# The last batch's eight expert units: four pairs of units, or two rounds of four

### What does this kernel compute?

```python
x = layernorm(x + attn(x))          # attn: forward and backward scan, joined by one projection
# mixture of experts on x
logits = einsum("btd,ed->bte", X, routing_W) + expert_bias
activation = sqrt(softplus(logits))
top_vals, top_idx = top_k(activation, 2)
combine = sum(one_hot(top_idx, 8) * top_vals[..., None], axis=-2)
hdn = silu(einsum("nd,edh->enh", Xf, rW1) + rb1[:, None, :])     # h = 128, 8 experts
y = einsum("enh,ehd->end", hdn, rW2) + rb2[:, None, :]
routed = einsum("ne,end->nd", combine, y)
shared = silu(X @ sW1 + sb1) @ sW2 + sb2
x = layernorm(x + shared + routed)
```

### What does the change do?

The eight units run in two rounds of four, (chunks 1 and 2), then (chunks 0 and 3). There are eight buffer sets, laid over memory of the scan that is no longer used, each with a PSUM bank of its own; hid and the small arrays are shared by unit n and unit n + 4. A table of phases (start, up, mix, down, end) gives the order of the rounds, and each engine goes, within a phase, through groups of steps for four units by turns. The loads of round 0 and of w1 and w2 are issued during the last window; the loads of round 1 are issued once round 0's first norm has read its own; all stores come behind the loads in the queue.

```diff
+ROUNDS = ((1, 2), (0, 3))
+TAIL = ((0, "start"), (0, "up"), (1, "start"), (0, "mix"), (0, "down"), (1, "up"), (0, "end"),
+        (1, "mix"), (1, "down"), (1, "end"))
+TAIL_PE = {"start": (("tr",),), "up": (("lg",), ("up0",), ("up1",), ("up2",), ("up3",), ("up4",)),
+           "mix": (("ct",), ("cb0",), ("cb1",), ("cb2",), ("cb3",)), "down": (("dn0", "dn1", "dn2", "dn3", "dn4"),),
+           "end": ()}
+TAIL_ACT = {"start": (("n0", "n1"), ("xt",)),
+            "up": (("h0", "h1"), ("h2", "h3"), ("h4", "h5"), ("sp",), ("h6", "h7"), ("h8",)),
+            "mix": (("ct",), ("SH",)), "down": (), "end": (("n2", "n3"),)}
+TAIL_DVE = {"start": (("b0", "b1", "v0", "v1"),), "up": (("lg",), ("q1", "q2", "q3", "q4", "q5", "q6", "q7")),
+            "mix": (("m0",), ("m1",), ("m2",), ("m3",)), "down": (("s2",),), "end": (("b2", "b3", "v2", "v3"),)}
+TAIL_POOL = {"start": (("a1", "a2"), ("g1", "e1", "r1", "k1")), "up": (("p1", "p2"),), "mix": (), "down": (),
+             "end": (("g2", "e2", "r2", "k2"),)}
+def tail_order(phases):
+
+    for r, phase in TAIL:
+        for group in phases[phase]:
+            for k in range(4):
+                for name in group:
+                    yield 4 * r + k, name
...
+        tail_large = [fw[:, 0:2048], fw[:, 2048:4096], flat[2](dt[:, :, :]), flat[2](b_rows[:, 0, :, :]),
+                      *[spare[:, 2048 * k:2048 * (k + 1)] for k in range(4)]]
+        tail_hid = [flat[2](h[:, :, :]), flat[2](p[:, :, :]), flat[3](xc[:, :, :, :]), flat[3](zs[:, :, :, :])]
+        tail_small = flat[2](u_pool[:, :, :])
+        tail_mb = [mb, fb, y, u_vec, *b_ps, *da_pool]
+        hid_size = EALL * UNIT
+        tail_sets = [ExpertSet(1 + n, carve(tail_large[n], *LARGE), carve(tail_hid[n % 4], (EALL, UNIT))[0],
+                               carve(tail_small[:, small_size * (n % 4):small_size * (n % 4 + 1)], *SMALL),
+                               tail_hid[n % 4][0:EALL, hid_size:hid_size + UNIT], tail_mb[n]) for n in range(8)]
+        w2_tail = set0.hid
...
+        units = [Window(None, d, BATCH, c, tail=4 * r + 2 * k + d)
+                 for r in range(2) for k, c in enumerate(ROUNDS[r]) for d in range(2)]
...
             def rest_of_it():
-                unit_store(neighbour(Window(NCHUNK, 0), -1))
-                last = Window(NCHUNK, 0)
+                last, gone = Window(NCHUNK, 0), neighbour(Window(NCHUNK, 0), -1)
+                for q in s_store:
+                    sp.wait_ge(q, gone.at(q, 32, -1))
+                sp.wait_ge(s_fw, gone.at(s_fw, 16))
+                sp.wait_ge(s_scan, last.at(s_scan, STEPS, -2))
+                for win in units[0:4]:
+                    fetch(win)
+                sp.wait_ge(set0.m_pe, gone.unit(set0.m_pe, MPE_AT["dn4"]))
+                sp.dma_start(wbuf[:, :], a["w1"]).then_inc(s_wt, 16)
+                sp.dma_start(w2_tail[:, :, :], a["w2"].rearrange("p (e m) -> p e m", e=EALL)).then_inc(s_wt, 16)
+                unit_store(gone)
...
                 for q in s_store:
                     sp.wait_ge(q, last.at(q, 32))
-                sp.wait_ge(set0.m_pe, Window(NCHUNK, 0).unit(set0.m_pe, MPE_AT["dn4"], -1))
                 sp.wait_ge(s_scan, last.at(s_scan, STEPS, -1))
-                sp.dma_start(wbuf[:, :], a["w1"]).then_inc(s_wt, 16)
-                sp.dma_start(w2_tail, a["w2"].rearrange("p (e m) -> p e m", e=EALL)).then_inc(s_wt, 16)
-
-                def one(pair):
-                    for win in pair:
-                        sp.wait_ge(win.x.m_act, win.unit(win.x.m_act, MACT_AT["n1"], -1))
-                        settle(sp)
-                        sp.wait_ge(win.x.m_pe, win.unit(win.x.m_pe, MPE_AT["up4"], -1))
-                        settle(sp)
-                        fetch(win)
-                    for win in pair:
-                        unit_store(win)
-                tail_units(sp, one)
...
+                for win in units[0:4]:
+                    sp.wait_ge(win.x.m_act, win.unit(win.x.m_act, MACT_AT["n1"]))
+                for win in units[4:8]:
+                    fetch(win)
+                for win in units:
+                    unit_store(win)
...
             def rest_of_it():
 
                 pool.wait_ge(s_scan, Window(NCHUNK, 0).at(s_scan, STEPS, -1))
-                nc.gpsimd.memset(set1.comb[:, :, :], 1.0).then_inc(s_set_pool, 1)
-
-                def one(pair):
-                    for s in sorted(MOE_POOL):
-                        for win in pair:
-                            for name in MOE_POOL[s]:
-                                expert(win, name)
-                tail_units(pool, one)
+                for win in units[0:4]:
+                    nc.gpsimd.memset(win.x.comb[:, :, :], 1.0).then_inc(s_set_pool, 1)
+                for k, name in tail_order(TAIL_POOL):
+                    expert(units[k], name)
```

More of the change, by code:

```diff
@@ L191, in build @@
                          thin[0:EALL, 0, DM:DM + UNIT], mb)
+        flat = {2: lambda v: v.rearrange("p a t -> p (a t)"), 3: lambda v: v.rearrange("p a b t -> p (a b t)")}
         spare = spread[:, :, :, :, :].rearrange("p a b c t -> p (a b c t)")
[L193 to L202, removed]
+        tail_large = [fw[:, 0:2048], fw[:, 2048:4096], flat[2](dt[:, :, :]), flat[2](b_rows[:, 0, :, :]),
[8 more added lines that the diff above has]
+        w2_tail = set0.hid
         s_exp, s_u, s_u_vec, s_scan = sem("s_exp"), sem("s_u"), sem("s_u_vec"), sem("s_scan")
@@ L227, in build @@
         PER.update({id(x): 32 for x in (*s_dt_s, *s_dtx_s)})
-        for x in (set0, set1):
+        for x in (set0, *tail_sets):
             PER.update({id(x.m_pe): len(MPE_AT), id(x.m_act): len(MACT_AT), id(x.m_dve): len(MDVE_AT),
@@ L239, in build, with __init__ @@
         class Window:
-            def __init__(self, j, d, b=None, c=None, tail=False):
+            def __init__(self, j, d, b=None, c=None, tail=None):
                 self.j, self.d, self.b, self.c = j, d, b, c
-                self.x = set1 if tail and d else set0
-                self.tail = tail
+                self.tail = tail is not None
+                self.x = tail_sets[tail] if self.tail else set0
                 self.index = 0 if j is None else 2 * j + d
@@ L247, in __init__ @@
                 self.after_unit = not (isinstance(b, int) and b == 0)
-                if tail:
-                    self.number = (c, 1, 1 if d else 2 * NCH * (BATCH - 1) + 1)
+                if self.tail:
+                    self.number = (0, 1, 0)
                 else:
@@ L279, in loops @@
             unit()
-        def tail_units(eng, one):
-            for c in range(NCH):
-                one([Window(None, d, BATCH, c, tail=True) for d in range(2)])
+        units = [Window(None, d, BATCH, c, tail=4 * r + 2 * k + d)
+                 for r in range(2) for k, c in enumerate(ROUNDS[r]) for d in range(2)]
         @block.sync
@@ L317, in _ @@
                 sp.sem_inc(q, 16)
-            for ex in (set0, set1):
-                sp.sem_inc(ex.s_out, 16)
-                sp.sem_inc(ex.s_mload, 48)
+            sp.sem_inc(set0.s_out, 16)
+            sp.sem_inc(set0.s_mload, 48)
             def put_rows(win):
@@ L469, in rest_of_it @@
                     sp.wait_ge(q, last.at(q, 32))
-                sp.wait_ge(set0.m_pe, Window(NCHUNK, 0).unit(set0.m_pe, MPE_AT["dn4"], -1))
                 sp.wait_ge(s_scan, last.at(s_scan, STEPS, -1))
-                sp.dma_start(wbuf[:, :], a["w1"]).then_inc(s_wt, 16)
-                sp.dma_start(w2_tail, a["w2"].rearrange("p (e m) -> p e m", e=EALL)).then_inc(s_wt, 16)
-                def one(pair):
-                    for win in pair:
-                        sp.wait_ge(win.x.m_act, win.unit(win.x.m_act, MACT_AT["n1"], -1))
-                        settle(sp)
-                        sp.wait_ge(win.x.m_pe, win.unit(win.x.m_pe, MPE_AT["up4"], -1))
-                        settle(sp)
-                        fetch(win)
-                    for win in pair:
-                        unit_store(win)
-                tail_units(sp, one)
-                sp.wait_ge(set0.s_out, 16 * (2 * NCH * (BATCH - 1) + NCH + 1))
-                sp.wait_ge(set1.s_out, 16 * (NCH + 1))
+                for win in units[0:4]:
[4 more added lines that the diff above has]
+                    unit_store(win)
+                sp.wait_ge(set0.s_out, gone.unit(set0.s_out, 16))
+                for win in units:
+                    sp.wait_ge(win.x.s_out, 16)
             loops(sp, window, rest_of_it)
@@ L550, in expert @@
                     act.wait_ge(ex.m_pool, win.unit(ex.m_pool, MPOOL_AT["k1" if t < 2 else "k2"]))
-                    if t == 0:
+                    if t == 0 and not win.tail:
                         act.wait_ge(ex.s_out, win.unit(ex.s_out, 16, -1))
@@ L561, in expert @@
                     act.wait_ge(ex.m_dve, win.unit(ex.m_dve, MDVE_AT["lg"]))
-                    act.wait_ge(ex.m_pool, win.unit(ex.m_pool, MPOOL_AT["p1"], -1))
+                    if not win.tail:
```

(32 more changed lines are left out.)

### What did one profiled run look like?

How to read it: one execution, slowest core, us unless ns; L and a number is a source line. 1 busy time by engine, 2 the same in 40 slices (tenths; PEclk the granted TensorE clock), 3 DMA queues, 4 the chain that set the end, 5 groups by cost and what they waited for, 6 DMA issues and landing times.

```text
span 4865.2 us, 42234 instructions
## 1 busy us (share of the span) xinstructions
PE 3952.0 (81%) x12818; PEld 1714.4 (35%) x12818; DVE 3676.6 (76%) x4072; ACT 2514.1 (52%) x4089; POOL 3811.0 (78%) x1674
## 2 busy tenths in 40 slices
PE   6778888888888888888888888888888888876666
PEld 2222222223333333333333333333333333333554
DVE  1888888888888888888888888888888888896111
ACT  2555555555555555555555555555555555553221
POOL 1888888888889888888988888889888888886111
PEclk8888888889989899999989899998989999887677
DMA  3233333334243433333334343334333433441000
GB/s 134 111 130 129 128 130 128 127 116 148 101 150 141 154 135 140 139 123 128 149 139 153 121 154 137 107 149 149 139 136 137 145 134 111 149 158 66 18 18 22
DMA packets 169434, 606.47 MB, mean 125 GB/s; under 512 B 16731, under 2 KB 66917, under 8 KB 121590
## 3 DMA queue, kind: packets, MB, share of 16 engines
q1 hardware_dynamic: 169206, 603.77, 33.4%
HBM read 508.81 MB, written 94.90 MB: 124 GB/s over the span
## 4 chain that ended last, share of the span: by engine, by line
PE 38%; POOL 20%; DVE 18%; issue 12%; ACT 10%; DMA 1%; SPq 0%; DVEq 0%; POOLq 0%; ACTq 0%
POOL p L730 11%; DVE h L879 9%; PE fb L970 6%; PE mb L1057 6%; PE fb L979 5%; POOL u_pool L719 5%; DVE u_vec L860 4%; PE y L1079 4%; PE mb L994 3%; PE fb L963 3%; PE b_ps L1067 2%; PE mb L1027 2%; ACT da_pool L595 2%; DVE small L838 1%; ACT xc L498 1%
## 5 line engine op out<-in xcount | busy, mean ns | idle before, releaser
L730 POOL TENSOR_TENSOR p<-h,c_rows 128x2048 f32<-128x2048 f32 x512 | 2316.3, 4524 | 568.1 <-DVE h L879 567.5
L879 DVE TENSOR_TENSOR_SCAN h<-da_vec,state,u_vec 128x512 f32<-128x512 f32 x1024 | 1309.9, 1279 | 421.4 <-ACT da_vec L595 307.6
L879 DVE TENSOR_TENSOR_SCAN h<-da_pool,state,u_pool 128x512 f32<-128x512 f32 x1024 | 1264.7, 1265 | 197.1 <-ACT da_pool L595 193.6
L719 POOL TENSOR_TENSOR u_pool<-spread,b_rows 128x1024 f32<-128x1024 f32 x512 | 1210.5, 2364 | 48.1 <-DMA spread<-dtx_d 48.1
L595 ACT ACTIVATE da_pool<-spread,a_neg 128x512 f32<-128x512 f32 x1024 | 698.8, 682 | 739.5 <-DVE h L879 738.7
L1067 PE MATMUL b_ps<-b_rows,ident 128*128 128x512 f32 x1024 | 636.1, 707 | 187.9 <-DVE u_vec L860 186.8
L595 ACT ACTIVATE da_vec<-spread,a_neg 128x512 f32<-128x512 f32 x1024 | 722.2, 717 | 86.0 <-DVE h L879 85.6
L1079 PE MATMUL y<-p,fold 128*32 128x512 f32 x4112 | 649.4, 710 | 141.5 <-POOL p L730 141.4
L860 DVE TENSOR_TENSOR u_vec<-b_ps,spread 128x512 f32<-128x512 f32 x1024 | 703.1, 687 | 17.0 <-PE b_ps L1067 1.8
L979 PE MATMUL fb<-x_t,fw 128*128 128x512 f32 x1024 | 515.6, 627 | 61.0 <-ACT zs L528 31.3
L970 PE MATMUL fb<-xi,fw 128*128 128x512 f32 x1024 | 471.8, 603 | 95.3 <-ACT xi L521 69.7
(11 more groups left out here) (135 smaller groups left out, 3603.5 us busy)
## 6 DMA issues: line engine op xcount, KB each, us to landing
spread<-dt_d SPq DMA_DIRECT2D x128, 1024.0 KB, 6.1
spread<-dtx_d SPq DMA_DIRECT2D x128, 1024.0 KB, 8.1
fw<-in_fw SPq DMA_DIRECT2D x33, 2048.0 KB, 10.4
wbuf<-in_w SPq DMA_DIRECT2D x49, 1152.0 KB, 7.2
b_rows<-bc SPq DMA_DIRECT2D x32, 1024.0 KB, 4.9
dt_d<-dt SPq DMA_DIRECT2D x32, 1024.0 KB, 5.0
dtx_d<-dt SPq DMA_DIRECT2D x128, 256.0 KB, 2.0
c_rows<-bc SPq DMA_DIRECT2D x128, 256.0 KB, 3.5
```

The costliest lines, as they stand in the source:

```text
L719: nc.gpsimd.tensor_tensor(u_pool[:, at:at + 2, :], dtx_s[:, i % 2, 2:4, :], b_rows[:, e, q:q + 1, :].broadcast_to([P, 2, T]), ALU.mult).th ...
L730: nc.gpsimd.tensor_tensor(p[:, to:to + 4, :], h[:, at:at + 4, :], c_rows[:, q:q + 1, :].broadcast_to([P, 4, T]), ALU.mult).then_inc(s_mul, 1)
L879: nc.vector.tensor_tensor_scan(h[:, s % RING, :], da, u, state[:, win.d, s:s + 1], ALU.mult, ALU.add).then_inc(s_scan, 1)
```

### What were the times without the change?

| | us |
|---|---|
| median of 3 runs | 4866.43 (4864.11 to 4873.94) |
| the profiled execution | 4866.98 |
| its span | 4865.2 |
| TensorE busy | 3952.0 (81%) |
| VectorE busy | 3676.6 (76%) |
| ScalarE busy | 2514.1 (52%) |
| GpSimd busy | 3811.0 (78%) |

### What was expected?

No engine is full in the tail; hand-overs and stops hold it. Steps from the last staging copy reach 138 us for round 0's down products and 269 at the end, against 378: 109 saved, so 4756 us, range 4728 to 4782.

### Faster or slower?

Change in run time: -2.4%.

The changed kernel takes 4751.07 us (median of 4 runs, 4745.74 to 4753.41), against 4865.7 us for the kernel before in its 4 runs; the ratio is 0.9759, with a 95% interval of 0.9745 to 0.9774. The prediction was 4756 us, faster.

What follows compares the result with a forecast made beforehand.

Steps and rivals of the forecast that it cites:

- start of up, round 0: Tail, first four units: norm, copy and router products take 12 us from the last staging copy.
- end of up: Tail, first four units: up products take 33.5 us and 3 for the slow clock, ending at 48 us.
- norm chains of round 1 done: GpSimd, in order: four powers of 3.3 us, eight sums of 1.24, four norm chains of 1.7, done at 68 us.
- mix done: Round 0: norm, copies, table load and SiLU to 83 us, then first product and three broadcasts, slow clock, to 100.
- down done: Round 0's down products: 34.8 us at the full clock and 3 to 4 more, ending at 138 us.
- end of up, round 1: Second four units: router and up products, behind round 0's down products, end at 178 us.
- norm chains of round 0 done: Second round's stop: powers to 182 us, then norm chains of the first four units to 190.
- mix and down done: Round 1: SiLU to 202 us, then mix and down products to 256.
- end: After round 1's down products: s2, norms and store, ending the tail at 269 us.
- The middle stop of round 0: Between up and mix: TensorE stands still some 20 us while GpSimd does powers, sums and norm chains until 68 us.
- The clock: After each stop granted clock 0.50 (1.2 GHz), 0.97 or 0.99 in dense stretches; four units' broadcasts 6.8 us.
- The strongest way to be wrong: Whole tail at 1.2 GHz, GpSimd queue delaying rounds: products 320 us, stalls 60 to 80, kernel 4880; slower chance 0.01.

### Why was the prediction right, and which of its reasons were not?

**The total.** The prediction was 4756 us from a tail of 269 us in place of 378. The tail measured 264.8 us and the kernel 4751.07 us. The main cause is that loads, stores and the shared stops no longer keep TensorE waiting as long. What happened is that TensorE, with the same 848 matmuls, stood idle for 46.3 us in the tail in place of 134.0 us, and was busy for 218.5 us in place of 244.0 us.

**What the gain is made of.** The prediction named two causes, that four units share each stop and that round 0 is loaded early. They are less than the whole. With all buffer sets and early loads, but rounds of two units one behind the other, the tail took 309.9 us; rounds of four one behind the other took 271.4 us; the full change took 264.8 us. Each tail is from one profiled execution. So the 113.2 us are (rounded pieces, which add up to 113.3):

| piece | us | from |
|---|---|---|
| no wait for loads ahead of the first transpose | 21.4 | idle 22.90 before, 1.54 with rounds of two |
| no store and load at the three hand-overs | 31.7 | idle 23.5 to 23.9 before, 13.08 with rounds of two |
| both experts of a unit copied one behind the other, and what else changed inside the pairs | 15.0 | the rest of 378.0 - 309.9 |
| rounds of four in place of two | 38.5 | 309.9 - 271.4 |
| round 1's start inside round 0 | 6.7 | 271.4 - 264.8 |

The largest piece, 21.4 and 31.7 us and so 53.1 us together, is loads that nobody waits for any more. With round 0's loads alone put back behind the last stores, the tail grew from 264.8 to 295.2 us; the hand-over share was not run alone. The wider rounds are second. The last two rows depend on the order in which they are added: with overlap in both kernels the width is worth 29.0 us (rounds of two, overlapped: 293.8 us), and the overlap is worth 16.1 us at width two. Of the 38.5 us of width 22.1 are idle time of TensorE (67.8 us with rounds of two, 45.7 us with rounds of four) and the rest is busy time at a higher clock. The last 6.7 us are clock alone, since TensorE stands idle for 45.7 and 46.3 us in the two kernels; they are small beside the 7.7 us between the changed kernel's own runs. My sum had most of this implicitly, because I walked the new tail step by step and never priced the causes; when I priced rounds of two in the same way I said 332 us and missed by 22. About 15 us of that miss is the work inside the pairs. The order of ScalarE's copies is the likely cause and is not shown, as that order was not run by itself: the row "PE mb waits for ACT hid, 14.9 us in total, 16 times" of the kernel before was there to be read.

**The steps of the sum.** All times are us from the end of the last staging copy:

| step | predicted | measured |
|---|---|---|
| start of up, round 0 | 12 | 11.7 |
| end of up | 48 | 45.2 |
| norm chains of round 1 done | 68 | 67.2 |
| mix done | 100 | 97.5 |
| down done | 138 | 136.9 |
| end of up, round 1 | 178 | 171.7 |
| norm chains of round 0 done | 190 | 183.4 |
| mix and down done | 256 | 252.5 |
| end | 269 | 264.8 |

The total is 4.2 us off because larger errors cancel. The two up phases with their routers were priced too long, by 2.5 us in round 0 (33.5 us in place of 36) and by 5.2 us in round 1 (34.8 in place of 40); round 0's down products were priced 1.4 us too short, and round 1's mix and down together 3.1 us (69.1 in place of 66). The prediction took 3.7 us for a group of up products of two units. That is the busy time of a group in the kernel before, where TensorE waits for ScalarE's copy between groups; without the wait a group of one unit follows the other after 1.73 us, so four and a half groups of four units take 18 times 1.73 us, 31.1 us, and 2.3 us more in round 0 for the slow clock. The router products of four units took 3.5 us in round 1, behind dense work at 1.00, where the sum leaves them 6.5 us; they took 6.6 us in round 0. The middle stop of round 0 was right to 1 us: GpSimd's four powers, eight sums and four norm chains, in order, end at 67.2 us. The 1.7 us for a norm chain stands in none of the rows that the prediction names for it; it measured 1.68 us.

**The clock: a right number from a wrong reason.** The prediction said that the granted clock is 0.50 after each stop, and priced the mix at the half clock (1.2 GHz) for that. The mix did run at 0.50 (21.8 us in round 0, 27.8 us in round 1). But the stop is not why it stayed there. The kernel before had the sign in it: at its second pair the first two groups of broadcasts behind the stop take 1.12 and 1.02 us, and the later ones, behind a wait of 2.76 us but with no gap between them, 1.91 us (timeline of TensorE, start us, us, what).

```profile
4632.74 1.12 PE L1041 MATMUL mb<-thin,ident 9*128 9x256 f32 x4
4633.71 1.02 PE L1041 MATMUL fb<-spread,ident 9*128 9x256 f32 x4
...
4641.37 1.91 PE L1041 MATMUL mb<-thin,ident 9*128 9x256 f32 x4
4643.07 1.91 PE L1041 MATMUL fb<-spread,ident 9*128 9x256 f32 x4
```

With TensorE kept busy through both stops the clock was 1.00 into round 1's broadcasts, fell to 0.50 in them behind a gap of 1.31 us, and stayed there for 20 us in which TensorE was fully busy; the tail was 268.0 us. With the stops as they were and the broadcasts contracted over 128 rows in place of 9, the clock went to 1.00 within the mix, a group took 0.86 us in place of 1.71 us, and the tail fell to 246.0 us, the kernel to 4729.93 us. So it is the nine-row products that keep the clock at a half in the mix. What lets it fall there is less clear: it fell behind a short wait with nine rows and with 128, and only with 128 did it come back within the mix. In round 1 the stop has a small share: with 128 rows, too, the first two groups behind it took 2.07 and 1.91 us. The broadcasts of the tail kept TensorE busy for 52.9 us in the kernel before and 53.5 us in the changed one, so the change neither cured nor worsened it. The page TensorE: Matmul & The Clock Gate of the Trainium skill says under What's actually happening that the throttled clock is the default and that activity releases it. The two levels are those of this trace, and the 128-row mix agrees; the nine-row mix, 0.50 at full busy time, is a case in which a busy engine was not released.

**The strongest way to be wrong** that the prediction gave was TensorE at 1.2 GHz through the whole tail, with about 4880 us. It did not come: the down products ran at 1.00 in both rounds, for 33.0 us in round 0. Its price was also too low. At the full clock the tail's products would take some 177 us (an estimate from the group times of the changed kernel: up 31.1, down 37.6, broadcasts 13.8, router 3.5 and transposes about 2.5 us in each round), so at the half clock some 354 us and not 320, and the kernel about 4910 us.

**What the rounds also saved.** ScalarE's table loads in the tail went from 8 to 4, one for softplus and one for SiLU in each round, at 1.28 us each; the whole kernel's ScalarE instructions fell from 4089 to 4085. What this is worth on the path was not measured. The page ScalarE: Activation LUTs of the Trainium skill gives 1283 ns for such a load (What ACT_TABLE_LOAD costs), and this trace agrees.

### What carries over to other kernels?

When a tail of independent units is slow, first look at what ended the idle time ahead of each unit's first product: here the loads behind the previous stores (53.1 us) were worth more than the wider rounds (38.5 us), and they need only buffers. Then count what a shared stop really holds: hiding the next round's start in it brings little where the same engine (here GpSimd) has to do both in order (6.7 us with rounds of four, 16.1 us with rounds of two). Walk the new order step by step for the time, but price each cause by itself as well, since a good total can rest on a wrong split.

### What did the runs show of the hardware that was not expected?

In the changed kernel, nine-row matmuls (9x256, weights 9x128) ran at a granted clock of 0.50 for 21.8 us of unbroken busy time in round 0, and the clock fell to that level while they ran: it was 0.98 at 4557 to 4559 us, and 0.50 from 4562 us on, behind a gap of 0.65 us. The same products with 128 rows, at the same place, also fell to 0.50 behind waits of 1.2 and 0.9 us, but came back while they ran and stood at 1.00 for the last 8 us of that mix. The full-height operand with zero weights halved the time of a group of four instructions from 1.71 to 0.86 us, and the tail's 128 such instructions kept TensorE busy for 35.4 us in place of 53.5 us. With extra products keeping TensorE busy ahead of the nine-row ones, the tail took 268.0 us in place of 264.8 us.
